# Mixture-of-experts product: from all eight experts densely after the attention loop to gathered token tiles inside its last block

**Profile.** The page is one execution under the profiler, slowest core; times in us unless marked ns, Lnnn a source line. Parts: engine busy times, 40 slices in busy tenths (PEclk is TensorE's granted clock), DMA queues, the critical chain, the costliest instruction groups (busy, mean ns, idle before and its releaser), DMA issues.

```text
span 3221.0 us, 97195 instructions; the slowest of 8 cores (3203.1 to 3221.0 us)
## 1 busy us (share of the span) xinstructions
PE 3125.6 (97%) x40231; PEld 1343.8 (42%) x40274; DVE 958.0 (30%) x2038; ACT 2008.6 (62%) x2100; POOL 179.8 (6%) x338
## 2 busy tenths in 40 slices
PE   6999999999999999999999999999999999999999
PEld 3434343434444443434343434344444433444444
DVE  3322231313132322222232313131313211355644
ACT  3777777777777777777777777777777777300000
POOL 1000001000000000000000010000000000000000
PEclk9999999999999999999999999999999999999999
DMA  9472727373644445362626262636353456312302
GB/s 173 78 130 51 127 57 128 78 125 81 104 102 85 103 86 111 73 127 51 115 61 131 51 130 64 128 66 116 78 107 73 86 97 158 92 66 75 106 23 105
DMA packets 112535, 305.67 MB, mean 95 GB/s; under 512 B 10736, under 2 KB 48624, under 8 KB 103920
## 3 DMA queue, kind: packets, MB, share of 16 engines
q0 software_dynamic: 53504, 207.69, 37.6%
q1 hardware_dynamic: 58608, 91.77, 8.8%
HBM read 465.67 MB, written 33.55 MB: 155 GB/s over the span
## 4 chain that ended last, share of the span: by engine, by line
PE 90%; issue 3%; DVE 3%; ACT 3%; DMA 1%; DVEq 1%; POOL 0%; ACTq 0%; POOLq 0%
PE P_F L577 25%; PE P_O L608 16%; PE P_S L592 16%; PE P_S L710 11%; PE P_F L528 7%; PE P_O L619 6%; PE P_F L541 3%; PE P_F L710 3%; ACT AR L430 2%; DMA AR<-wvT 1%; PE P_F L553 1%; DVE yst L836 1%; DVE lst L724 1%; DVE lst L723 1%; PE P_F L499 1%
## 5 line engine op out<-in xcount | busy, mean ns | idle before, releaser
L430 ACT ACTIVATE AR<-P_S 128x1024 bf16<-128x1024 f32 x2048 | 1979.7, 1021 | 744.6 <-PE P_S L594 743.4
L577 PE MATMUL P_F<-AR 128*32 128x512 bf16 x16384 | 1056.2, 379 | 5.8 <-issue 5.4
L592 PE MATMUL P_S<-AR 64*128 64x512 bf16 x2048 | 636.9, 382 | 50.3 <-ACT AR L430 43.9
L594 PE MATMUL P_S<-AR 64*128 64x512 bf16 x2048 | 642.0, 383 | 0.4 <-issue 0.4
L608 PE MATMUL P_O<-AR 128*32 128x512 bf16 x8192 | 634.6, 385 | 4.7 <-issue 3.7
L577 PEld LDWEIGHTS P_F<-AR 128*32 128x32 bf16 x16384 | 442.5, 97 | 456.6 <-issue 31.4
L619 PE MATMUL P_O<-AR,onesb 128*32 128x512 bf16 x4096 | 401.6, 380 | 0.2
L710 PE MATMUL P_S<-AR 128*128 128x512 bf16 x1598 | 358.4, 379 | 3.5 <-DVE AR L845 1.3
L592 PEld LDWEIGHTS P_S<-AR 64*128 64x128 bf16 x2048 | 146.7, 93 | 421.2 <-issue 391.5
L608 PEld LDWEIGHTS P_O<-AR 128*32 128x32 bf16 x8192 | 131.9, 95 | 365.5 <-issue 365.1
L246 POOL DMA_DIRECT2D AR<-win x256 | 137.9, 546 | 2562.4 <-PE P_F L577 2557.4
(11 more groups left out here) (85 smaller groups left out, 1113.5 us busy)
## 6 DMA issues: line engine op xcount, KB each, us to landing
AR<-win POOLq DMA_DIRECT2D x256, 512.0 KB, 7.9
AR<-wout POOLq DMA_DIRECT2D x64, 1024.0 KB, 14.7
AR<-xb SPq DMA_DIRECT2D x48, 512.0 KB, 9.7
md<-AR SPq DMA_DIRECT2D x128, 128.0 KB, 6.8
AR<-md SPq DMA_DIRECT2D x8, 2048.0 KB, 11.0
out<-AR SPq DMA_DIRECT2D x16, 512.0 KB, 2.6
AR<-AR SPq DMA_DIRECT2D x30, 256.0 KB, 3.6
xtd<-AR SPq DMA_DIRECT2D x8, 512.0 KB, 6.0
```

What stands on the lines that cost most here:

```text
L430: ac.activation(AR[:, o:o + 1024], self.pS[n % 2][:, 0:1024], AF.Exp, bias=-EXPS).then_inc(S["exp"], 1)
L577: mm = pe.matmul(self.BK["F0"][r:r + 32, 0:512], self.AR[:, a + r:a + r + 32], self.AR[:, w:w + 512], start=(kt == 0), stop=(kt == 31))
L592: pe.matmul(self.pS[n % 2][:, 0:512], AR[0:64, k0:k0 + 128], AR[0:64, q0:q0 + 512], start=True, stop=True)
L594: pe.matmul(self.pS[n % 2][:, 512:1024], AR[64:128, k0:k0 + 128], AR[64:128, q0:q0 + 512], start=True, stop=True).then_inc(S["st"], 1)
```

**Starting point.**

- time, median of 3 runs: 3219.36 us (3218.25 to 3220.02)
- the profiled execution's own time: 3222.5 us
- its span on the slowest core (core 2): 3221.0 us
- spans of the eight cores: 3203.1 to 3221.0 us
- granted TensorE clock, mean: 0.997 to 0.998 of full speed
- busy, share of the span: TensorE 97%, ScalarE 62%, VectorE 30%, GpSimd 6%
- chain of work that ended last: TensorE 90%, issue 3%, VectorE 3%, ScalarE 3%, DMA 1%

**Reference program.**

```python
def _L0_ffn_ref(x, w_gate, w_in, w_out):          # x: layer-normed tokens
    xt = x.reshape(-1, D)                         # D = 1024, 8 experts, top 2
    logits = (xt @ w_gate.T).astype(jnp.float32)
    top_logits, top_idx = jax.lax.top_k(logits, TOP_K)
    top_gates = jax.nn.softmax(top_logits, axis=-1).astype(x.dtype)
    gates = (jax.nn.one_hot(top_idx, E) * top_gates[..., None]).sum(axis=1)
    for e in range(E):
        h = xt @ w_in[e].T                        # no nonlinearity in between
        y = y + gates[:, e:e + 1] * (h @ w_out[e].T)
...
x = x + _L0_attn_ref(xn, ...) + _L0_ffn_ref(xn, ...)
# attention: 16 heads, softmax(QK)V + xn, then one mean and variance per batch
```

**Change tried.** The gate logits are now ranked on the chip during block 8 (`dve_route`, `pe_rank`): each token gets two row numbers in a list sorted by expert, in which every expert starts at a multiple of 128 rows, 39 tiles at most. The normed tokens are stored to DRAM, and GpSimd scatters each token row to its two places with indirect transfers in blocks 9 to 12. All slots up to number 50 of block 14 share the expert products (`M_LAST`); the last 78 slots have none. In slots 6 to 25 of the last block TensorE applies one M_e to each of the 39 tiles, two tiles a slot; the tile is loaded with a transposing transfer, all eight M_e stay in SBUF, and the one of the tile is addressed by a register. VectorE copies the products out, SyncE stores them to DRAM, GpSimd gathers two rows for each token, and VectorE scales and adds them to x, eight tiles in slots 38 to 59 and eight after the loop. ScalarE's normalisation and VectorE's last addition follow the loop. The diff is cut; left out are the ranking, the address constants, the fill of the sorted list with copies of token rows ahead of the scatter, and the loads and stores of the normed rows.

```diff
-M_AT = (R_M0, R_QT, R_P)
+
+R_M = 0
+R_ACC = 0
+R_YL = 32768
+R_ZG = 49152
...
+NTILE = 2 * NTO + NE - 1
...
     for c in range(M_FIRST):
         cost[c] = 1000.0
+    for i in range(M_LAST, NB * SLOTS):
+        cost[i] = 1000.0
     lo, hi = 0.0, 40.0
...
+def apply_tiles(b, c):
+
+    if b < NB - 1 or c < S_AP:
+        return range(0)
+    i = (c - S_AP) * AP_PER
+    return range(min(i, NTILE), min(i + AP_PER, NTILE))
...
+            if r in at:
+                self.scatter(g, at[r])
+        for par in range(4):
+            g.wait_ge(S["zst%d" % par], 16 * ((NTILE - 1 - par) // 4 + 1))
+        for k in range(2 * NTO):
+            self.gather(g, k)
...
+    def scatter(self, g, t):
+
+        if t == 0:
+            g.wait_ge(self.S["xsf"], 16 * len(S_FILL))
+            g.wait_ge(self.S["routed"], 1)
+        g.wait_ge(self.S["rowl"], 16 * 4 * (t // 4 + 1))
+        for j in range(2):
+            g.indirect_dma_start(
+                out=self.dram["xs"],
+                out_offset=bass.IndirectOffsetOnAxis(
+                    ap=self.sb["slots"][:, 2 * t + j:2 * t + j + 1], axis=0),
+                in_=self.stage(t % 4), in_offset=None
+                ).then_inc(self.S["sc"], 16)
+
+    def gather(self, g, k):
+
+        if k >= 8:
+            g.wait_ge(self.S["comb"], k - 7)
+        g.indirect_dma_start(
+            out=self.zg(k), out_offset=None, in_=self.dram["zd"],
+            in_offset=bass.IndirectOffsetOnAxis(
+                ap=self.sb["slots"][:, k:k + 1], axis=0)
+            ).then_inc(self.S["zg%d" % (k % 8)], 16)
...
     def load_m(self, sy, e):
+
         S = self.S
         for par in range(2):
             sy.wait_ge(S["mst%d" % par], 16 * 8 * (e + 1))
-        if e == 0:
+        if e < 3:
             sy.wait_ge(S["f1_full"], F1["v", NB - 1, 3] + 1)
-        elif e == 1:
-            sy.wait_ge(S["st"], 2048)
-        elif e == 2:
-            sy.wait_ge(S["av"], 2048)
-            sy.wait_ge(S["f1_free"], F1["otr", 127] + 1)
+        elif e < 5:
+            sy.wait_ge(S["f0_full"], NG - 8)
         else:
-            sy.wait_ge(S["yph"], 32 * (e - 2))
-        o = M_AT[e % 3]
+            sy.wait_ge(S["f0_full"], NG)
+        o = R_M + e * 8192
         sy.dma_start(
             out=self.AR[:, o:o + 8192].rearrange("p (ic n) -> p ic n", ic=8),
             in_=self.dram["md"][e].rearrange("(ic p) n -> p ic n", p=128)
-            ).then_inc(S["mld%d" % (e % 3)], 16)
-
-    def load_base(self, sy, t):
-        S = self.S
-        if t == 0:
-            sy.wait_ge(S["f0_full"], NG)
-            sy.wait_ge(S["yst"], 16 * 2 * NBO)
-        if t >= 2:
-            sy.wait_ge(S["base"], t - 1)
-        sy.dma_start(out=self.ybase(t), in_=self.dram["yd"][t]
-                     ).then_inc(S["yl%d" % (t % 2)], 16)
-        sy.dma_start(out=self.xbase(t),
-                     in_=self.dram["xb"][t * 128:(t + 1) * 128, :]
-                     ).then_inc(S["xl%d" % (t % 2)], 16)
+            ).then_inc(S["mld"], 16)
+
+    def turn(self, sy, i):
+
+        S = self.S
+        if i == 0:
+            sy.wait_ge(S["f1_full"], F1["v", NB - 1, 3] + 1)
+            sy.wait_ge(S["sc"], 16 * 2 * NTO)
+        if i >= 4:
+            sy.wait_ge(S["f1_full"], F1["ap", i - 4] + 1)
+        sy.dma_start_transpose(
+            out=self.xs_t(i), in_=self.dram["xs"][i * 128:(i + 1) * 128, :]
+            ).then_inc(S["xst%d" % (i % 4)], 16)
+
+    def store_z(self, sy, i):
+        S = self.S
+        sy.wait_ge(S["zev"], 2 * (i + 1))
+        sy.dma_start(out=self.dram["zd"][i * 128:(i + 1) * 128, :],
+                     in_=self.zrow(i)).then_inc(S["zst%d" % (i % 4)], 16)
...
+                if MMS[i + 1] == 32 * NG and MMS[i] < 32 * NG:
+                    for e in range(3, NE):
+                        self.load_m(sy, e)
+                    for k in range(4):
+                        self.turn(sy, k)
+        for i in range(NTILE):
+            if i + 4 < NTILE:
+                self.turn(sy, i + 4)
+            self.store_z(sy, i)
+        sy.wait_ge(S["f0_full"], NG + NTILE)
+        sy.wait_ge(S["yst"], 16 * 2 * NBO)
+        for t in range(NTO):
+            sy.dma_start(out=self.acc(t),
+                         in_=self.dram["xb"][t * 128:(t + 1) * 128, :]
+                         ).then_inc(S["xl"], 16)
+        for t in range(NTO):
+            sy.dma_start(out=self.yl(t), in_=self.dram["yd"][t]
+                         ).then_inc(S["yl"], 16)
+        for t in range(NTO):
+            sy.wait_ge(S["fin"], t + 1)
+            sy.dma_start(out=self.dram["out"][t * 128:(t + 1) * 128, :],
+                         in_=self.acc(t)).then_inc(S["store"], 16)
...
+        ac.wait_ge(S["yl"], 16 * NTO)
+        ac.wait_ge(S["comb"], 2 * NTO)
         for t in range(NTO):
-            ac.wait_ge(S["yl%d" % (t % 2)], 16 * (t // 2 + 1))
-            if t >= 2:
-                ac.wait_ge(S["base"], t - 1)
-            ac.activation(self.x32(t % 2), self.ybase(t), AF.Identity,
+            if t >= 8:
+                ac.wait_ge(S["fin"], t - 7)
+            ac.activation(self.zg(t), self.yl(t), AF.Identity,
                           bias=small[:, 9:10], scale=small[:, 8:9]
...
+    def pe_apply(self, pe, i):
+
+        S, x = self.S, self.xs_t(i)
+        if i == 0:
+            pe.wait_ge(S["routed"], 1)
+            pe.wait_ge(S["mld"], 16 * NE)
+        pe.wait_ge(S["xst%d" % (i % 4)], 16 * (i // 4 + 1))
+        pe.reg_load(self.r_e, self.sb["em"][0:1, i:i + 1])
+        me = pe.snap(self.r_e, min_val=0, max_val=8192 * (NE - 1))
+        for dc in range(2):
+            if dc == 0:
+                pe.wait_ge(S["f0_free"], NG + i)
+            else:
+                self.f1_acquire(pe, F1["ap", i])
+            last = None
+            for kt in range(8):
+                m0 = me + (kt * 1024 + dc * 512)
+                last = pe.matmul(self.BK["F%d" % dc][:, 0:512], x[:, kt, :],
+                                 self.AR[:, bass.ds(m0, 512)],
+                                 start=(kt == 0), stop=(kt == 7))
+                self.free_address(pe, me, m0, kt + dc)
+            last.then_inc(S["f%d_full" % dc], 1)
+        pe.free_register(pe.get_value_cache().lookup(me).val)
...
+        self.pe_otr(pe, 127)
+        self.f1_acquire(pe, F1["stat"])
+        pe.wait_ge(S["stin"], 1)
+        pe.matmul(self.BK["F1"][:, 0:2], sb["ones"][:], sb["small"][:, 2:4],
+                  start=True, stop=True).then_inc(S["f1_full"], 1)
...
+    def dve_zev(self, dv, i):
+        S = self.S
+        if i >= 4:
+            dv.wait_ge(S["zst%d" % (i % 4)], 16 * (i // 4))
+        z = self.zrow(i)
+        dv.wait_ge(S["f0_full"], NG + i + 1)
+        dv.tensor_copy(z[:, 0:512], self.BK["F0"][:, 0:512]
+                       ).then_inc(S["zev"], 1)
+        dv.engine_nop().then_inc(S["f0_free"], 1)
+        dv.wait_ge(S["f1_full"], F1["ap", i] + 1)
+        dv.tensor_copy(z[:, 512:1024], self.BK["F1"][:, 0:512]
+                       ).then_inc(S["zev"], 1)
+        dv.engine_nop().then_inc(S["f1_free"], 1)
+
+    def dve_comb(self, dv, t):
+
+        S, a, gs = self.S, self.acc(t), self.sb["gs"]
+        dv.wait_ge(S["xl"], 16 * NTO)
+        for j in range(2):
+            k = 2 * t + j
+            dv.wait_ge(S["zg%d" % (k % 8)], 16 * (k // 8 + 1))
+            g = gs[:, 16 + t:17 + t] if j == 0 else gs[:, t:t + 1]
+            dv.drain()
+            dv.scalar_tensor_tensor(a, self.zg(k), g, a, ALU.mult, ALU.add
+                                    ).then_inc(S["comb"], 1)
...
+        if b == B_RT and c in S_RT:
+            self.dve_route(dv, S_RT.index(c))
+        for i in apply_tiles(b, c):
+            self.dve_zev(dv, i)
+        if b == NB - 1 and c >= S_CB and (c - S_CB) % CB_STEP == 0:
+            if (c - S_CB) // CB_STEP < N_CB:
+                self.dve_comb(dv, (c - S_CB) // CB_STEP)
...
+        self.dve_norm(dv, 127)
+        self.dve_ystat(dv, NB - 1)
+        self.dve_stat_in(dv)
+        self.dve_comb(dv, N_CB)
+        self.dve_stat_out(dv)
+        for t in range(N_CB + 1, NTO):
+            self.dve_comb(dv, t)
+        for t in range(NTO):
+            dv.wait_ge(S["tmp"], t + 1)
+            dv.drain()
+            dv.tensor_add(self.acc(t), self.acc(t), self.zg(t)
+                          ).then_inc(S["fin"], 1)
```

More of the change, by code:

```diff
@@ L7 @@
 BF16 = mybir.dt.bfloat16
+I32 = mybir.dt.int32
+U32 = mybir.dt.uint32
 ALU = mybir.AluOpType
@@ L24 @@
 R_W = 0
-R_XTB = 0
-R_M0 = 16384
 R_WOUT = 24576
@@ L49 @@
 S_V = (29, 30, 31, 32)
+O_TRI, O_DESC, O_THR, O_TIX, N_RT = 0, 128, 256, 384, 704
+O_H0, O_H1, O_A, O_B, O_RK, O_N, O_MK = 704, 832, 960, 1088, 1216, 1344, 1472
+O_CMP, O_SM = 1600, 1920
+AR_BASE = 16512
+B_RT = 8
+S_RT = (36, 38, 41, 44, 46, 48, 50, 52)
+S_RANK = 43
+S_FILL = (8, 24, 42)
+B_SC = (9, 10, 11, 12)
+M_LAST = 14 * 64 + 50
+S_AP = 6
+AP_PER = 2
+S_CB = 38
+CB_STEP = 3
+N_CB = 8
 NU = 2 * NE
@@ L134, in f1_items @@
                     n += 1
```

(228 more changed lines are left out.)

82 lines of the change are left out of this document (31 added, 51 removed).

**Predicted.** The prediction took TensorE to bound the whole kernel before: 3219 - 307 (matmuls gone) + 50 (idle slots) + 70 (tail) + 30 (loads) = 3062 us. It predicted 3060 us, 8 times in 10 between 3000 and 3140 us.

**Effect.** Run time went down by 2.8%.

The changed kernel takes 3128.35 us against 3219.64 us; the ratio is 0.9715 with a 95% interval of 0.9696 to 0.9734, so it is faster by 2.85%, 91 us.

What follows compares the result with a forecast made beforehand.

Steps and rivals of the forecast that it cites:

- "135 us" for 624 matmuls: Apply stage: 624 matmuls at 0.216 us each need 135 us in place of 442, so 307 us go.
- 58 slots idle TensorE for 0.85 us each, 50 us: Last 78 slots, 20 holding tiles: the other 58 are bound by ScalarE's exponentials, about 2.05 us, adding 50 us.
- The tail, 70 us: Behind the loop, formerly hidden: additions 22 us, normalisations 20 us, gathers, statistics and stores 28 us; 70 us added.
- The loads, 30 us: Last five matrices, first transposing loads, and x and y (12 MB) in front of the additions: 30 us added.
- The way to be slower: Tile loads: 39 transposing transfers of 12 us one after another take 468 us, total about 3390 us; chance of slower 0.06.
- the other three terms: Times given back in the last block and behind it: idle slots 50 us, tail 70 us, loads 30 us.

Runs made afterwards that it cites:

- the run with later additions: Changed kernel with the first eight additions of tiles in slots 46, 48, ... 60 of the last block, not 38, 41, ... 59; 3130.5 and 3103.8 us.
- the run without routing: Kernel before, dense apply kept, with only the expert products taken out of the last 78 slots and spread over earlier ones; 3255.75 us, ratio 1.0111.

**Why the prediction was right, and where its sum was off.**

The forecast was faster, 3060 us in a range of 3000 to 3140; 3128 us came. The direction held, and so did its reason, that TensorE's dense stage is most of what can go; the gain was 91 us and not 159.

The main cause of the measured outcome is that the dense apply stage went. Before, 2048 matmuls of 0.216 us stood in 442 us in which TensorE was the only limit; after, 624 are left, which at the same step are 135 us. That is 307 us off the path, and of them 216 were given back. The spans of the slowest cores add up: 3221.0, less 443.7 for the old stage, plus 34 as the loop without products in its last 78 slots ends later, plus 29 for the routing, plus 233 by which the last block is longer (350.2 us with the tiles against 117.2 us in the old kernel with the products likewise taken out of its last 78 slots), plus 54.6 by which the tail grew from 3.9 to 58.5 us, gives 3127.9 us; 3128.0 was measured.

**"135 us" for 624 matmuls was the term that failed.** I took the 0.216 us step of the old apply stage for a matmul whose moving operand is addressed by a register. Each of these has three register operations ahead of it in TensorE's queue. They run while the matmul before is still in the array, but the queue takes 0.306 us to get through them and issue the next matmul (0.317 us on average), and that became the step. With the addresses as constants, all transfers and the per-tile register loads kept, the step was 0.216 us again, the apply stage fell from 238.5 to 162.4 us and the kernel took 3050.6 us, 77 us less. 55 us of it lie inside the groups of eight matmuls, the rest between groups and ahead of tiles. Without the register loads as well it took 3045 to 3048 us, so beside matmuls with constant addresses the load per tile costs nothing that can be seen; what it costs where the addresses wait for it was not tried. With this term right the gain would have been some 169 us.

**The routing was left out of the sum.** I gave the ranking and the scatters no time, as VectorE was busy only 30% of the span. Beside the old kernel with the products taken out of its last 78 slots, the block with the ranking took 18 us longer on the slowest core and the blocks to the last one 11 us more: 29 us. VectorE's ranking is the smaller part of it: 14 of the 18 us had been lost before its first step, around two stops of TensorE of 4.1 and 3.8 us without a named releaser, 16 to 17 us after the kernel had issued 4 MB of fill for the list of tokens sorted by expert, and with TensorE's granted clock at 0.50 right behind each. That the fill causes the stops is not shown, and they are not the same on every core: the block took from 179.2 to 197.1 us, against 174.7 to 176.6 us without routing.

**"58 slots idle TensorE for 0.85 us each, 50 us" was too much.** The old kernel with the products taken out of its last 78 slots was 36 us slower in all, its loop 34 us longer, 0.44 us a slot; 58 slots at that rate are 25 us. I had read TensorE's own work, 1.2 us, from a single slot, which lacked the rarer parts; on average it was 1.46 us, and ScalarE's pace was 1.92 us and not 2.05.

**The tail, 70 us, was 55.** It grew from 3.9 to 58.5 us. The additions were there, 14 of them in 19.2 us; the 16 normalisations (18.2 us) and the 16 last additions (21.0 us) run side by side, 22.4 us together. The statistics ahead of them (12.8 us) and the last stores (4.0 us) took 17 of the 28 us that I had put for gathers, statistics and stores.

**The loads, 30 us, came to 24, in other places.** The first tile waited only 3 us, for its transposing load, as the matrices landed under ScalarE-bound slots; the additions waited for x, which stopped ScalarE for 13.6 us, and an unnamed releaser stopped it for 7.0 us, which I count here though no run shows that the loads caused it. In this stretch 16.1 MB moved at 316 GB/s, and the DMA engines were busy for 0.97 of it.

**The way to be slower did not come.** I feared transposing loads of 12 us one after another; the median to landing was 3.5 us with up to four on their way. The Trainium skill, "DMA: Bandwidth & Descriptors", section "Latency and other measured facts", gives 261 GB/s for a transposing transfer with a non-contiguous middle dimension and about 350 to 400 GB/s for a contiguous one, by which the 256 KB of a tile would take an estimated 0.7 to 1.0 us; the 3.5 us here run from issue to landing, and no run here isolates the transfer itself.

The misses add up: 77 for the register operations, 29 for the routing, less 25 for the slots, less 15 for the tail, less 6 for the loads is 60 us, and 68 were missed. That the time came inside the range is in part luck: the 106 us of the first two alone would have made 3168 us of the sum's 3062, and the 46 us by which the other three terms were too dear brought it back.

**What to carry to other kernels.**

Cutting a stage that is pure TensorE time by two thirds does pay, but price what decides where the operands lie: count the register instructions per matmul in the queue and set the time that they hold the queue (here some 0.095 us each, not the 36 ns shown) beside the matmul's step, for three of them here made 0.216 us into 0.306. A register load per tile cost nothing once the arithmetic per matmul was gone, so an address that is built once for many matmuls should pay; that was not tried, and the constants of the experiment gave most tiles another expert's matrix, so they show the price and are no way out. And work that leaves a full loop's end makes new ends: here ScalarE-bound slots, 12 MB of loads in front of the last additions, and a tail that had been hidden. Look also at a full loop while large transfers run in it: behind 4 MB of fill TensorE itself stopped here, though it is not shown that the fill was the cause.

**What the runs showed of the hardware that was not expected.**

Register operations in TensorE's queue overlapped with the running matmul and cost time all the same. Each is shown at 36 ns, but they started 0.092 and 0.097 us apart and the next weight load 0.064 us after the third, so that a step took 0.306 us and with constant addresses 0.216 us. By these starts two of them would make a step of an estimated 0.21 us and be hidden. A load of a register from SBUF in the same queue, 0.30 us, left no trace in the time where no such operations stood in the queue, 161.8 against 162.4 us for the stage.

ScalarE stood 7.0 us (on the slowest core of the run with later additions 21 us in four parts) with no releaser that the profile knows, though its next scores were ready at 2979.2 us and it went on at 2986.6; the DMA engines were busy for 0.98 of that stop and for 0.86 to 0.98 of the three longer ones of the other run. TensorE stopped in the same unnamed way for 4.1 and 3.8 us behind the fill of the sorted list. The Trainium skill, "Runtime: NRT & Kernel Launch", section "Instruction fetch mechanics", says that an engine fetches its instructions in blocks of 16 KiB through a DMA queue of its own. The trace agrees for TensorE's stops: a packet of 16,384 bytes of an instruction queue starts in each (1500.35 and 1544.68 us), and there is none between 1485.2 and 1500.3 us, where the run without routing has one at 1490.9. It does not for ScalarE's: no packet of an instruction queue starts in its 7.0 us, nor in the stops of 8.1 and 10.0 us. That fetches stood behind the fill's transfers is argued, not shown, and what stopped ScalarE stays open.
